# Decoder layer on one core: order of the first block slot, of the first self-attention pair, and of scatters and bank copies in the last six pairs

## What was changed

In the first slot TensorE multiplies q before v, the query weight is loaded before the value weight, x is turned after v, and the two minima of group 0 go from GpSimd to VectorE. In slot 2 TensorE's output product of group 1 goes behind the first two ff1 products. In pair 0 the first cross-attention tail piece ("tokens0") moves to the early pieces, and the second rotary half is filled and read ahead of the next scores and maxima. In pairs 26 to 31 scatters are split between places ahead of and behind the normalisation of the odd unit: ahead of it 1, 1, 2, 2, 0, 4, behind it 0, 0, 3, 3, 4, 4 (before: ahead 2, 2, 4, 4, 0, 0, behind 0, 0, 0, 0, 6, 6). VectorE instead of ScalarE copies one odd bank in pairs 26 and 27 and both in pairs 28, 31 and 32.

```diff
...
         FINISH = ("turn", "logits", "gates", "b2")
         EVEN_ON_ACT = 5 * PPG // 2
+
+        def copied_by_vector(G, r):
+            return G in (26, 27) and r == 0 or G in (28, 31, 32)
+
         EARLY_PIECE = {3: "turn", 7: "pick"}
...
         def early_pieces(G):
-            return piece_of(EARLY_PIECE, G)
+            return ([("tail", TAIL_AT[0], B - 1)] if G == 0 else []) + piece_of(EARLY_PIECE, G)
...
         def mid_pieces(G):
             g, n = divmod(G, PPG)
-            tail = [("tail", TAIL_AT[n], B - 1)] if g == 0 and n in TAIL_AT else []
+            tail = [("tail", TAIL_AT[n], B - 1)] if g == 0 and n and n in TAIL_AT else []
             outs = [("out", 1, g - 1)] if 1 <= g < NG and n == 1 else []
...
                          DENSE_K + 26: 6, DENSE_K + 28: 7}
         STATS_AFTER = {DENSE_K + 15: 0, DENSE_K + 24: 1, DENSE_K + 30: 2}
-        SCATTER_AT = {22: 3, 23: 3, 24: 3, 25: 3, 26: 2, 27: 2, 28: 4, 29: 4, 30: 6, 31: 6}
+        SCATTER_AT = {22: (3, 0), 23: (3, 0), 24: (3, 0), 25: (3, 0), 26: (1, 0), 27: (1, 0), 28: (2, 3), 29: (2, 3), 30: (0, 4), 31: (4, 4)}
         EARLY_BATCHES = -(-(3 * SA + E) // 4)
...
         GATHERED = [(m_sc, 16 * 3 * ST)] + [(g_y[i], 0) for i in range(8)]
-        def scatters(G):
-
-            done = sum(n for at, n in SCATTER_AT.items() if at < G)
-            return range(done, done + SCATTER_AT.get(G, 0))
+        def scatters(G, second):
+
+            done = sum(sum(n) for at, n in SCATTER_AT.items() if at < G)
+            first, then = SCATTER_AT.get(G, (0, 0))
+            return range(done + first, done + first + then) if second else range(done, done + first)
...
             for name, k in list(BIAS.items())[4:9]:
                 sp.dma_start(brow[k * NBLK:(k + 1) * NBLK, :], t["L0_attn_" + name]).then_inc(s_rows, 16)
+            block_weight("Wq", wqkvo[:, 0, 0, :])
             block_weight("Wv", wqkvo[:, 0, 2, :])
-            block_weight("Wq", wqkvo[:, 0, 0, :])
             load_x(1)
...
                 for what, n in slot_steps(POOL_SLOT, s):
                     blk, g = n // NG, n % NG
-                    if what == "em":
+                    if what == "em" and n:
                         pool.wait_ge(p_ek, n + 1)
+                        if n == 1:
+                            pool.wait_ge(p_K, 2)
                         pool.tensor_scalar(ek[:, n % 2, :], ek[:, n % 2, :], 1.0, None, ALU.min).then_inc(p_em, 1)
-                    if what == "e1":
+                    if what == "e1" and n:
                         pool.wait_ge(p_eq, n + 1)
+                        if n == 1:
+                            pool.wait_ge(p_Q, 1)
                         pool.tensor_scalar(eq[:, n % 2, :], eq[:, n % 2, :], 1.0, 1.0, ALU.min, ALU.subtract).then_inc(p_e1, 1)
...
                 if G == 5:
                     cross_rms(B - 1)
-                if G < 30:
-                    for i in scatters(G):
-                        scatter(i)
+                for i in scatters(G, False):
+                    scatter(i)
                 if G < PAIRS:
                     normalised_probs(2 * G + 1)
-                if G >= 30:
-                    for i in scatters(G):
-                        scatter(i)
+                for i in scatters(G, True):
+                    scatter(i)
                 for step in halves_of(G)[1:]:
...
                 if G >= 2:
                     keep(G - 2)
-                for piece, fg in early_pieces(G):
-                    if piece == "turn":
-                        finish(piece, fg, spare_place((piece, fg)))
+                for step in early_pieces(G):
+                    if step[0] == "turn":
+                        finish(step[0], step[1], spare_place(step))
                 if n == 2 and 1 <= g < NG:
...
                     exps(2 * G + 1, (1, 0))
                 if G >= 1:
-                    for i, r in enumerate((0, 1)):
-                        act.wait_ge(c_t, 3 * (G - 1) + 2 + i)
+                    for r in [r for r in range(2) if not copied_by_vector(G, r)]:
+                        act.wait_ge(c_t, 3 * (G - 1) + 2 + r)
                         act.activation(PTc[:, 1, r, :], bank[5 - r], ACT.Copy).then_inc(c_pt[1 - r], 1)
...
                     blk, g = n // NG, n % NG
                     if what == "K":
+                        if n == 0:
+                            dve.wait_ge(p_ek, 1)
+                            nc.vector.tensor_scalar(ek[:, 0, :], ek[:, 0, :], 1.0, None, ALU.min).then_inc(p_em, 1)
                         dve.wait_ge(p_em, n + 1)
...
                     if what == "Q":
+                        if n == 0:
+                            dve.wait_ge(p_eq, 1)
+                            nc.vector.tensor_scalar(eq[:, 0, :], eq[:, 0, :], 1.0, 1.0, ALU.min, ALU.subtract).then_inc(p_e1, 1)
                         dve.wait_ge(p_e1, n + 1)
...
             def pair_step(G):
                 g, n = divmod(G, PPG)
+                if G == 0:
+                    read_spare(halves_of(0)[0])
+                    for step in early_pieces(0):
+                        read_spare(step)
                 if G < PAIRS:
...
                         read_spare(step)
                 halves = halves_of(G)
-                for step in halves[:1]:
+                for step in halves[:1] if G else []:
                     read_spare(step)
+                for r in [r for r in range(2) if copied_by_vector(G, r)]:
+                    dve.wait_ge(c_t, 3 * (G - 1) + 2 + r)
+                    dve.wait_ge(c_pv, G - 1)
+                    nc.vector.tensor_copy(PTc[:, 1, r, :], bank[5 - r]).then_inc(c_pt[1 - r], 1)
                 for step in next_pieces(G):
...
                     finish("choose", g - 1)
                     finish("weigh", g - 1)
-                if G:
-                    for step in halves[1:]:
-                        read_spare(step)
+                for step in halves[1:]:
+                    read_spare(step)
                 if G < PAIRS:
...
                     self_max(2 * G + 2)
                     self_max(2 * G + 3)
-                if G == 0:
-                    read_spare(halves[1])
                 if G == PAIRS:
...
                     self_scores(0)
+            def block_steps(s):
+
+                steps = slot_steps(PE_SLOT, s)
+                if s == 0:
+                    return [("k", 0), ("q", 0), ("v", 0)]
+                if s == 2:
+                    steps.remove(("o", 1))
+                    steps.insert(steps.index(("ff1_1", 0)) + 1, ("o", 1))
+                return steps
+
             for s in range(SLOTS):
                 for c in PE_AHEAD.get((s, None), ()):
                     context_step(c)
-                for what, n in slot_steps(PE_SLOT, s):
+                for what, n in block_steps(s):
                     blk, g = n // NG, n % NG
...
                             pe.wait_ge(p_KV, 2 * n)
                         projected(2, n, bank[2], p_v)
+                        if n == 0:
+                            for later in range(1, NG):
+                                x_turned(later, bank[X_BANK[later]])
                     if what == "q":
...
                             pe.wait_ge(p_rq, n)
                         projected(0, n, bank[3], p_q)
-                        if n == 0:
-                            for later in range(1, NG):
-                                x_turned(later, bank[X_BANK[later]])
                     if what == "o":
...
             def pair_step(G):
+                halves = halves_of(G)
                 if G >= 1:
                     turn_even(G - 1)
+                else:
+                    fill_spare(halves[0])
                 for step in early_pieces(G):
                     fill_spare(step)
-                halves = halves_of(G)
-                for step in halves[:1]:
-                    fill_spare(step)
+                if G >= 1:
+                    for step in halves[:1]:
+                        fill_spare(step)
                 if G == PAIRS:
...
                 for step in next_pieces(G) + v_fill(G):
                     fill_spare(step)
-                if G:
-                    for step in halves[1:]:
-                        fill_spare(step)
+                for step in halves[1:]:
+                    fill_spare(step)
                 for step in mid_pieces(G):
...
                 if G + 1 < PAIRS:
                     self_scores(G + 1)
-                if G == 0:
-                    fill_spare(halves[1])
                 if G >= 1:
```

## The program it belongs to

```python
for i in range(4):                                   # stage 1: four blocks, elementwise linear attention
    Q = elu(x @ Wq[i] + bq[i]) + 1; K = elu(x @ Wk[i] + bk[i]) + 1; v = x @ Wv[i] + bv[i]
    KV = einsum('nsh,nsh->nh', K, v); Ksum = sum(K, axis=1)
    V = Q * KV[:, None, :] / (Q * Ksum[:, None, :] + 1e-06)
    x = ln(gelu(gelu(V @ Wo[i] + bo[i])) + x); x = ln(gelu(gelu(x @ W1[i] + b1[i]) @ W2[i] + b2[i]) + x)
...                                                  # stage 2: cross attention, 16 heads of 8, with a mask
xn = rmsnorm(x, gamma1)                              # stage 3: causal self-attention, 16 heads of 64, with rotary halves
attn = softmax(where(causal, rope(q) @ rope(k).T / 8, -inf)); attn_out = (attn @ v) @ o_w + o_b + xn
an = rmsnorm(attn_out, gamma2)                       # then 31 experts, the best three of each token, and a shared one
gates = top 3 of softmax(an @ router_w + router_b)
out = shared(an) + sum_e gates[e] * expert_e(an) + an + attn_out
```

## Baseline

| | before |
|---|---|
| time, median of three runs | 851.66 us (850.49 to 853.27) |
| the profiled execution's own time | 849.04 us |
| its span | 847.3 us |
| granted TensorE clock, mean | 0.977 |
| TensorE matmul, weight load busy | 775.1 us (91%), 532.9 us (63%) |
| VectorE, ScalarE, GpSimd busy | 649.7 (77%), 603.1 (71%), 547.4 us (65%) |

### Profiler output for the unedited kernel

The page is one execution under the profiler, slowest core; times in us unless marked ns, Lnnn a source line. Parts: engine busy times, 40 slices in busy tenths (PEclk is TensorE's granted clock), DMA queues, the critical chain, the costliest instruction groups (busy, mean ns, idle before and its releaser), DMA issues.

```text
span 847.3 us, 17228 instructions
## 1 busy us (share of the span) xinstructions
PE 775.1 (91%) x5325; PEld 532.9 (63%) x5325; DVE 649.7 (77%) x2369; ACT 603.1 (71%) x1521; POOL 547.4 (65%) x620
## 2 busy tenths in 40 slices
PE   5899999998979999999979999999989987989995
PEld 2344444444556777677646678678767766888774
DVE  4788888888977988888967886786796654365688
ACT  4587787786588999999746675775877786454345
POOL 4888888887754233333466876865859786564664
PEclk9799999999989999999999999999999998999998
DMA  8400000000005111100122322232222245265212
GB/s 238 128 2 0 1 1 0 2 0 1 0 2 150 58 58 51 46 2 2 33 60 60 75 70 57 53 75 55 56 74 73 65 135 162 91 185 152 65 40 72
DMA packets 57851, 51.88 MB, mean 61 GB/s; under 512 B 11586, under 2 KB 43042, under 8 KB 57762
## 3 DMA queue, kind: packets, MB, share of 16 engines
q1 hardware_dynamic: 55394, 46.05, 19.7%
q0 software_dynamic: 2304, 4.72, 2.0%
q10 hardware_dynamic: 64, 0.02, 0.0%
HBM read 21.66 MB, written 12.32 MB: 40 GB/s over the span
## 4 chain that ended last, share of the span: by engine, by line
PE 54%; POOL 19%; DVE 11%; issue 8%; ACT 7%; ACTq 0%; DVEq 0%; POOLq 0%
PE psum L2123 5%; PE psum L2290 5%; DVE area L1536 4%; PE psum L2151 4%; PE psum L2140 4%; PE psum L2450 4%; PE psum L2430 4%; PE psum L2352 4%; PE psum L2173 3%; POOL area L973 3%; POOL area L887 3%; PE psum L2501 3%; PE psum L2007 2%; POOL area L884 2%; POOL rT L752 2%
## 5 line engine op out<-in xcount | busy, mean ns | idle before, releaser
L1297 ACT ACTIVATE area<-area,negmax 128x128 f32<-128x128 f32 (+1 forms) x256 | 113.0, 446 | 62.1 <-DVE negmax L1536 61.5
L973 POOL TENSOR_TENSOR area<-area,rinv 128x1024 f32<-128x1024 f32 (+1 forms) x52 | 81.6, 1569 | 54.6 <-DVE rinv L1847 54.3
L1145 ACT ACTIVATE area<-area,negmax 128x256 f32<-128x256 f32 x256 | 108.8, 504 | 0.0
L1536 DVE CUSTOM_DVE_ANT_0 area<-psum,area 128x256 f32<-128x256 f32 x256 | 93.2, 420 | 18.0 <-PE psum L2108 17.2
L1522 DVE SCALAR_TENSOR_TENSOR area<-psum,ccol,cs 128x1024 f32<-128x1024 f32 x64 | 82.0, 1281 | 18.0 <-PE psum L2151 17.8
L1536 DVE CUSTOM_DVE_ANT_0 area<-psum,maskc 128x128 f32<-128x128 f32 (+1 forms) x256 | 73.6, 353 | 17.6 <-PE psum L2173 16.9
L2123 PE MATMUL psum<-ident,area 128*128 128x128 f32 x512 | 70.9, 279 | 8.7 <-DVE area L1578 7.3
L2151 PE MATMUL psum<-area,qkw 128*128 128x512 f32 x128 | 67.1, 607 | 6.9 <-DVE area L1522 5.4
L2123 PEld LDWEIGHTS psum<-ident,area 128*128 128x128 f32 x512 | 56.9, 142 | 18.1 <-issue 11.0
L2290 PE MATMUL psum<-area 128*128 128x512 f32 x128 | 63.6, 600 | 1.0
L778 POOL TENSOR_TENSOR ve<-mv,eps_o 128x2 f32<-128x2 f32 x8 | 1.6, 194 | 92.7 <-DVE mv L1504 92.7
(11 more groups left out here) (316 smaller groups left out, 2085.6 us busy)
## 6 DMA issues: line engine op xcount, KB each, us to landing
area<-area SPq DMA_DIRECT2D x256, 64.0 KB
slot_out<-area SPq DMA_DIRECT2D x17, 256.0 KB, 2.4
area<-slot_in SPq DMA_DIRECT2D x8, 512.0 KB, 3.9
slot_in<-gate SPq DMA_DIRECT2D x5, 768.0 KB, 4.7
area<-in_L_ffn_re_w SPq DMA_DIRECT2D x14, 256.0 KB, 3.7
area<-in_mask_BxSxS_ik SPq DMA_DIRECT2D x8, 256.0 KB, 3.6
area<-in_L_attn_W SPq DMA_DIRECT2D x5, 256.0 KB, 6.5
area<-in_x SPq DMA_DIRECT2D x4, 256.0 KB, 3.5
```

Source lines behind the costliest of these rows:

```text
L973: pool.tensor_tensor(p4, p4, rinv[:, u % 4, 0:4].unsqueeze(2).to_broadcast([128, 4, w]), ALU.mult).then_inc(c_pn, 1)
L1145: last = act.activation(P[:, n % 4, r, mm, :], P[:, n % 4, r, mm, :], ACT.Exp, bias=negmax[:, n % 4, r, mm:mm + 1], scale=-1.0)
L1297: last = act.activation(Pc[:, u % 4, r, mm, 0:w], Pc[:, u % 4, r, mm, 0:w], ACT.Exp, bias=negmax[:, u % 4, r, mm:mm + 1], scale=-1.0, accu ...
L1536: return nc.vector.tensor_tensor_reduce(out=dst, in0=scores, in1=mask, scale=scale, scalar=HIGHEST, op0=ALU.add, op1=ALU.min, accum_out=low)
```

## Forecast, written ahead of the run

Each of three places had its own limit, with TensorE nearly always busy from 40 us on; 2.7 + 1.5 + 1.5 + 2.5 = 8.2 us saved gave 843.5 us, range 839.5 to 848.5.

## Timing with the edit

New time over old: 0.9888, so faster.

| | before | after |
|---|---|---|
| time, median | 851.08 us (847.59 to 853.27, 4 runs) | 841.0 us (840.82 to 841.25, 4 runs) |
| span of the profiled execution | 847.3 us | 839.3 us |
| mean granted TensorE clock | 0.977 | 0.986 |
| TensorE matmul busy, same 5325 matmuls | 775.1 us | 770.3 us |

The ratio of after to before is 0.9888, 95% interval 0.9857 to 0.9920: 10 us of medians, 8.0 us between the two profiled executions. Of these 8.0 us, 4.8 are the same matmuls running shorter (775.1 to 770.3) and 3.2 are less idle time of TensorE (847.3 - 775.1 = 72.2 against 839.3 - 770.3 = 69.0).

A forecast was written before the change was run, and what follows sets the result against it.

The forecast's parts named there:

- The sign: Whole kernel: faster by over 0.3%, chance 0.88; within 0.3%, 0.07; slower, 0.05.
- the three places: First block slots, first self-attention pair and last six pairs, each touched by the change and each with its own limit.
- the four terms: First slot 2.7 us, slot 2 1.5, first self-attention pair 1.5, last six pairs 2.5: sum 8.2 us.
- The first term: First block slot: q ahead of v, about 1.5 us, and minimum on VectorE, 0.5 instead of 1.93 us; taken as 2.7.
- The second term: Slot 2: two ff1 products fill TensorE's wait for V of the next group, by estimate 1.5 us.
- What the ramp saves is kept to the end: From 40 us on TensorE is busy 19.72 of 20 us, so the ramp's saving lasts to the end.
- The first pair: First self-attention pair: VectorE's read moves ahead of eight maxima; half of TensorE's 2.98 us wait goes, 1.5 us.
- The last six pairs: Waits of 1.88, 2.19 and 1.81 us mostly removed by moved scatters and VectorE's copy; net 2.5 of a possible 5.9.
- the new wait: Last normalisation of the last six pairs: eight scatters stand ahead of it instead of six, 2.5 us more.
- the limit by the last scatter: End of the last six pairs: slots' loads wait for the last scatter, which ends only some 2.5 us sooner.
- The rival that the clock alone made the gain: Whole kernel, posed with the experiments: the 8 us come from mean clock rising 0.977 to 0.986; no chance given.
- The way to a slower kernel that was named: VectorE holds inverses and maxima behind copies, eight scatters stall TensorE, a late weight loses the ramp's gain: 854 us; slower 0.05.

The follow-up runs named there:

- the combined version: Whole change without slot 2's move, pair 31 scattering 2 and 6, router exponentials behind ScalarE's even-bank copy, one pair 32 bank back on ScalarE: 837.26 us.

## Afterwards

### Why the forecast was right, and which of its terms were off

**The main cause.** The change made the kernel 10 us faster (851.1 to 841.0; run again on another occasion, 850.5 to 840.6). The larger share comes from the last six self-attention pairs, where GpSimd's scatters stood ahead of the normalisations that TensorE waits for: with only that part made the kernel took 845.0 us against 851.3, 6.3 us less. The new places of the scatters gave 4.6 of it (846.7 alone) and VectorE's copies 2.0 (847.7 against 849.7 alone). The edits of the first block slots (the ramp) alone gave 2.5 us, those of the first pair alone 1.5, with an interval that reaches no difference. The three medians add up to 10.3 us, a sum that is uncertain by about 4 us. The forecast was 843.5 us, within 839.5 to 848.5, from a sum of 8.2 us. The sign and the three places were right. Two of the four terms had wrong sizes, some 1.5 us too much in the ramp and some 2 to 4 us too little in the last six pairs, and these partly cancelled; so the number was in part luck. And the sum had no term for the clock.

**The ramp: forecast 2.7 + 1.5, measured 2.5 (0.5 to 4.6 by the interval).** The first term said that q ahead of v, and the minimum on VectorE, bring V of the first group forward by 2.7 us. TensorE's product with V started at 18.06 us instead of 20.54, 2.5 us sooner. The minimum took 0.43 us on VectorE against 1.93 on GpSimd (and 0.43 against 1.52 for the key half); with both put back on GpSimd the product started at 19.59 and the kernel took 1.3 us more. The order of q and v brought the other 1.0 us, where 1.5 had been put on it. The Trainium skill, "GPSIMD Engine Reference", section Key points, puts VectorE at about twice GpSimd's speed for elementwise work; here it was 3.5 to 4.5 times, and the measurement decides. The second term, 1.5 us for the output product moved behind two ff1 products, was an estimate without a row of its own, and it was wrong: the wait there was half of that. TensorE before:

```profile
32.79 1.13 PE L2253 MATMUL psum<-area 128*128 128x512 f32 x2 [0.72 <-DVE area L1645]
```

The next step started at 34.02 us with the move and 33.94 without, and without it the kernel took 839.7 us against 840.6.

**"What the ramp saves is kept to the end".** This rested on a stretch in which TensorE was busy for 19.72 of 20 us. In a single execution it held only in part. The lead was 3.1 us at 45 us and 1.5 at 433. It went where the clock fell to its lower level behind waits of 0.56 and 0.47 us that the kernel before had as well, at full clock: the same product took 2.08 us against 1.12. In another execution of the kernel after it took 1.13, and the lead of 2.5 us reached the pairs. With the ramp alone TensorE came 3.3 us sooner to the normalisation behind four scatters; its wait there grew from 2.19 to 3.78 us, the matmuls behind it ran at the lower clock, and 0.3 us were left. The median of 12 runs was 2.5 us lower. A lead of the bottleneck engine is kept only as far as the other engines can follow.

**The first pair: forecast 1.5, measured 1.5 alone and 2.8 by leaving it out of the whole.** The forecast took half of a wait of 2.98 us, for VectorE's read of a half that stood behind eight maxima. The wait became one of 1.12 us, and waits of 0.47 and 0.31 us came behind it. Across the pair TensorE's lead grew by 2.4 us: 1.1 of that are less idle time and 1.4 are shorter matmuls (14.56 to 13.19 us busy), as the granted clock between 440 and 460 us rose from 0.91 to 1.00. So half of the wait was somewhat more than the idle time that went, and the slower matmuls behind the wait had no term.

**The last six pairs: forecast 2.5, measured 6.3 alone (4.1 to 9.4 by the interval) and 4.1 in the pair of traces.** This is the term that was most off. The forecast took the waits of 1.88, 2.19 and 1.81 us, 5.9 in all, as nearly gone, and took back 3.4 us for a new wait at the last normalisation and for the slots, whose loads wait for the last scatter.

First, the new wait. Eight scatters ahead of the last normalisation instead of six were charged with 2.5 us. TensorE's wait for it was 1.53, and with two of these scatters put behind it the kernel gained 0.9 us (839.7 against 840.6, intervals that overlap), so by estimate the charge was about 1.

Second, the limit by the last scatter. GpSimd's copies that follow the last scatter, before and after:

```profile
725.12 5.73 POOL L1036 COPY area<-area 128x256 f32 x16
```

```profile
718.33 5.74 POOL L1043 COPY area<-area 128x256 f32 x16
```

The last scatter ended 6.8 us sooner. But 3.9 us of that had come into the stage with the leads of the ramp and the first pair, so the stage's own share was 2.9 (3.3 with the last six pairs' part alone), near the forecast's 2.5. What failed is that this is a limit. TensorE turned the first slot 8.0 us sooner, at 725.97 instead of 733.95 us, right behind its own output projections and a wait of 0.56 us in both, for which the traces name no transfer (that of the copies alone names VectorE's read of the last projection): its own work set the time, and its lead of 8.0 us was more than the scatters' 6.8.

Third, the clock. The granted clock in three of the four stretches of 10 us there (the number behind the five busy times; the fourth stretch had 1.00 before and 0.96 after), before, then after:

```profile
680.00:690.00 10.00, 8.12 (x69) 6.45 (x65) 4.96 (x32) 8.13 (x31) 8.86 (x8) 0.83 0.31 80
...
700.00:710.00 10.00, 7.33 (x59) 5.53 (x59) 4.75 (x21) 6.61 (x22) 4.48 (x4) 0.83 0.45 135
710.00:720.00 10.00, 8.04 (x75) 6.78 (x74) 3.27 (x20) 6.76 (x25) 8.27 (x8) 0.84 0.58 177
```

```profile
680.00:690.00 10.00, 8.26 (x77) 6.69 (x79) 6.60 (x39) 8.80 (x33) 7.74 (x7) 1.00 0.47 129
...
700.00:710.00 10.00, 9.45 (x93) 7.67 (x92) 4.66 (x22) 6.33 (x23) 8.02 (x8) 0.87 0.69 204
710.00:720.00 10.00, 7.33 (x64) 5.64 (x63) 1.29 (x2) 4.23 (x6) 8.57 (x12) 1.00 0.23 74
```

Before, TensorE stood still 1.88, 2.19 and 1.81 us in this stage and three of the four stretches had a clock near 0.83; after, one had 0.87, one 0.96, and two 1.00. Sixteen score products took 2.45 us at the lower level and 1.58 at the full one. Of the 4.1 us that this stage gained between the two profiled executions, 2.8 are shorter matmuls and only 1.3 are less idle time, because new waits of 1.30, 0.50, 0.73 and 1.53 us came for the old ones. By idle time alone the forecast's 2.5 us were too much; the clock, which it had at nothing, made up for that and more. A wait is paid once as idle time and, in some executions, again as slower matmuls behind it.

Why the medians say 6.3 us and the traces less (4.1, and 2.9 at the end with this part alone) is not settled. The interval reaches down to 4.1, and the profiled execution of the kernel before, 849.04 us, was a fast one of a kernel whose median was 851.3.

**The rival that the clock alone made the gain is not borne out, but the clock carries a part of it.** The scatters alone, the copies alone, the last six pairs' part and the ramp alone each gave a gain whose interval lies clear of none, and the medians add. How large the clock's part is stays open. Between the two profiled executions 4.8 of 8.0 us are shorter matmuls, at clocks of 0.977 and 0.986. In 55 executions of the kernel before, the time falls by 4.1 us for each 0.01 of mean clock; the whole change's mean clock is higher by 0.006 (0.984 against 0.978), so by that estimate some 2.5 of its 10 us go with the clock. No run held the clock fixed, and the slope differs between versions: over six runs of the whole change it was 1.9 us for each 0.01, and over ten runs with the scatters alone the time did not fall with the clock at all.

**The way to a slower kernel that was named** was VectorE holding inverses and maxima behind copies, eight scatters holding TensorE, and a weight that lands late in the ramp. The second happened, at 1.53 us. The first did not show: the copies alone made the kernel 2.0 us faster. Nor did the third: in the first slot of the kernel after, TensorE has no wait for a weight.

### What to carry to other kernels

On an engine that works in order, a step nobody waits for (here a scatter, one every 1.26 us) belongs behind the step that the bottleneck waits for. Count the queued steps ahead of each awaited one, pair by pair, and move the balance until the wait reads zero, as the split 2 and 6 in the last pair did. Let a freer engine copy where the usual one sits in other work. Read the real wait at a place before filling it: the move in slot 2 filled 0.7 us and gave nothing that the runs show. When a wait of TensorE is priced, add a term for the clock behind it, and look for the new waits that come in its place. Take medians of many runs, for one trace shows one case of the clock.

### What the runs showed of the hardware

The kernel before took 845.8 to 854.8 us in 55 executions, with mean granted clocks of 0.971 to 0.985, and its time follows the clock (correlation -0.78, 4.1 us for each 0.01). The same instructions of one kernel, the kernel after, ran behind the same waits (0.56 and 0.47 us) at the full level in one execution and at the lower one in another, 1.13 against 2.08 us. The Trainium skill, "TensorE: Matmul & The Clock Gate", section Part 1, names the two levels, 1.2 and 2.4 GHz; the ratio of the durations here, 1.8, is near theirs. The whole change's ten executions spread by 2.3 us only (839.9 to 842.2), the combined version's six by 5.8.

For the same 128x512 in float32, a one-input step (minimum, or minimum and subtraction) took 0.43 us on VectorE and 1.52 or 1.93 us on GpSimd. Scatters queued back to back on GpSimd started 1.26 to 1.27 us apart, each busy for 0.96 us.
